# A two-layer graph network on one core: part of layer 0's row fetches moved from indirect DMAs to TensorE

## The chip, the cores and the metric

One core of one Trainium2 chip. The metric is the device time of the kernel in microseconds (us), a median over several runs. The program runs on five engines with their own instruction streams: TensorE (PE in the profile, with PEld for its weight loads), VectorE (DVE), ScalarE (ACT), GpSimd (POOL) and SyncE (SP). They wait for each other by semaphores only, and each engine takes its instructions in the written order.

## The reference

6250 nodes of 96 features, 200000 edges sorted by destination, edge attributes of 96 features. Cut to what matters:

```python
# layer 0: attention over incoming edges
h = x @ W;  a_src, a_dst = h @ att_src, h @ att_dst
e = leaky_relu(a_src[src] + a_dst[dst], 0.2)
e = exp(e - segment_max(e, dst)[dst])
out = segment_sum(h[src] * (e / segment_sum(e, dst)[dst]), dst)
x = layernorm(x + tanh(out + bias))
# layer 1
h = gelu(x @ W_pre + b_pre)
z = x + segment_sum(h[src] * edge_attr, dst)
x = layernorm(x + z + gelu(gelu(z @ W1 + b1) @ W2 + b2))
```

The destinations crowd at low node numbers, so a run of 1024 sorted edges covers few nodes at the start and more at the end.

## The kernel before

Edges are taken in 196 groups of 1024, each as 8 tiles of 128 edges (one edge a partition). Five groups make a round (`SLOTS` = 5 buffers, `u` = 0 to 4), 39 rounds and one last short group. Rounds 0 to 18 are "narrow": a group's destinations are held in a window of 40 nodes (`SLIM`); rounds 19 to 38 are "wide", with 72 (`WIN`). Layer 0 runs all rounds, then layer 1 runs them again; the loop over rounds is `groups`, with the first rounds written out and the others in two hardware loops.

Layer 0, one group `g` in slot `u`:

- SP loads source and destination numbers; POOL then issues one indirect DMA for each of the 8 tiles (L690), which brings 128 rows of `table0` in HBM (98 numbers a row: the node's features, a one, and its source score). A slot's numbers are loaded again once its group is summed, so POOL can run up to about four groups ahead of the rest.
- ACT (`weights`, `away`, `given`) writes the distance of each edge from each node of the window (L747), copies the source scores out of the rows when these have landed (L760, `given`), and takes the exponentials (L777). It calls `given` for the next group ahead of the exponential of this one.
- DVE (`attend`) starts a group at L1328, after `given`: largest score a node (L1298), running maximum with help of PE (L1307 to L1341), rescaling of the sum `acc`, addition of the sum of the group before (L1348), and ends it at L1352.
- PE (`attend`) does, in this order: the first half of group `g`'s weighted sum (L995, four tiles), a transposition and a product that spread group `g+1`'s maximum (L989, L991, which wait for DVE in the middle of its group `g+1`), and the second half of the sum (L995).

After some rounds a "chunk" of 384 finished nodes goes through `middle` (bias, tanh, norm, the projection for layer 1) on all of DVE, ACT and PE, from L1412 to L1406 on DVE. PE does its first product of a chunk (L1024) after the first half of the sum of the round's last group.

Layer 1 already fetches one tile of each group on PE: DVE compares the tile's 128 source numbers with the node numbers of a block (L1494, a matrix of ones and zeros for up to five tiles at a time), and PE multiplies each such matrix with the block's rows, kept in SBUF as three bfloat16 parts (L1080, 288 columns); DVE adds the three parts (L1510). Layer 0 does no such thing: all its tiles come by L690.

## Time and profile before

| | us |
|---|---|
| median of 3 runs (lowest, highest) | 3726.81 (3725.36, 3728.01) |
| profiled execution: time, span | 3727.25, 3725.4 |
| POOL busy | 2782.7 (75% of the span) |
| DVE busy | 2438.7 (65%) |
| PE busy | 2392.9 (64%) |
| ACT busy | 1283.2 (34%) |

The span is the profiler's, from the first instruction to the last; 1.85 us lie around it. Layer 0 takes about the first 1970 us. The granted clock is a share of TensorE's full 2.4 GHz: 0.50 is the lower of its two levels, 1.2 GHz. A busy share is an average over stages with different limits; what each stage waits for is read from the rows below.

### The profile page before, as it was taken

Reading aid. Unit: us, or ns where it says so; the run is one execution under the profiler, and the core shown is the slowest. Engines: PE = TensorE matmul, PEld = TensorE weight load, DVE = VectorE, ACT = ScalarE, POOL = GpSimd, SP = SyncE. Lnnn points to the kernel's source line nnn. Section 1 sums busy time; section 2 is a strip of 40 time slices with the busy share of each in tenths; the row PEclk is TensorE's granted clock in tenths of the full one; section 3 lists DMA queues with packets and bytes.
Section 4 is the critical chain, followed back from the end, with each engine's and each line's share of the span. In section 5 each row is a group of like instructions: output and inputs, shape, how many; then the busy total and the mean of one; then the engine's idle time right before and its main releaser. Section 6 shows DMA issues by size and latency. Waiting matters only on the chain.

```text
span 3725.4 us, 66838 instructions
## 1 busy us (share of the span) xinstructions
PE 2392.9 (64%) x16640; PEld 1946.2 (52%) x16641; DVE 2438.7 (65%) x6240; ACT 1283.2 (34%) x3893; POOL 2782.7 (75%) x2950
## 2 busy tenths in 40 slices
PE   6433343434344444444445988999988989999887
PEld 3333333333333333333334777777776777777775
DVE  7544444444466666566666777777777788888885
ACT  5433343434455555555553111111111211111222
POOL 7777777777777777777775777777777777777776
PEclk7555555555555555555556999999999999999997
DMA  5222222222222222222224443444334443444343
GB/s 101 43 42 42 41 44 42 43 42 43 43 43 44 43 44 43 43 43 45 43 45 98 94 94 90 96 93 94 95 91 95 93 95 91 97 97 96 92 96 69
DMA packets 351632, 254.24 MB, mean 68 GB/s; under 512 B 254126, under 2 KB 279219, under 8 KB 351388
## 3 DMA queue, kind: packets, MB, share of 16 engines
q0 software_dynamic: 94016, 146.16, 19.2%
q1 hardware_dynamic: 242753, 99.71, 11.7%
q10 hardware_dynamic: 14618, 6.14, 0.6%
q14 instruction: 216, 1.76, 0.2%
q8 instruction: 29, 0.48, 0.1%
HBM read 244.43 MB, written 7.25 MB: 68 GB/s over the span
## 4 chain that ended last, share of the span: by engine, by line
POOL 62%; issue 25%; ACT 3%; DVE 3%; DMA 2%; PE 2%; ACTq 1%; DVEq 0%; POOLq 0%; SPq 0%
POOL rows L690 62%; ACT onehot L747 1%; DMA rows<-table,src_i 1%; DMA src_i<-in_src_dram 1%; PE bank L1080 1%; ACT L790 1%; DVE score L1350 0%; ACTq L740 0%; ACT pair L767 0%; DVE hot L1494 0%; PE bank L1029 0%; PE bank L995 0%; DVE newp L1341 0%; DVE cand L1315 0%; DVE cand L1314 0%
## 5 line engine op out<-in xcount | busy, mean ns | idle before, releaser
L690 POOL DMA_INDIRECT rows<-table,src_i x2850 | 2695.8, 946 | 896.1 <-issue 861.4
L1080 PE MATMUL bank<-node,hot 128*128 128x288 bf16 x9310 | 1232.2, 295 | 29.3 <-issue 15.4
L995 PE MATMUL bank<-onehot,rows 128*97 128x72 f32 (+1 forms) x3048 | 585.0, 369 | 812.0 <-ACT onehot L777 812.0
L1080 PEld LDWEIGHTS bank<-node,hot 128*128 128x128 bf16 x9310 | 932.8, 101 | 286.7 <-issue 18.1
L995 PEld LDWEIGHTS bank<-onehot,rows 128*97 128x97 f32 x3048 | 530.8, 281 | 851.4 <-issue 788.9
L1494 DVE TENSOR_SCALAR hot<-node,key 128x642 bf16<-128x642 int16 x1862 | 870.1, 538 | 134.0 <-PE bank L1080 83.1
L900 ACT ACTIVATE pair<-dst_i 128x8 f32<-128x8 int32 x196 | 35.3, 180 | 1174.7 <-DVE rows L1520 909.1
L747 ACT ACTIVATE onehot<-iota,far_dst 128x72 f32 (+1 forms) x1564 | 384.3, 328 | 22.9
L1328 DVE SCALAR_TENSOR_TENSOR other<-onehot,bank 128x576 f32<-128x576 f32 (+1 forms) x196 | 121.8, 621 | 404.8 <-ACT bank L760 333.8
L1067 PE MATMUL bank<-onehot,rows 128*96 128x40 f32 (+1 forms) x3128 | 309.1, 257 | 91.3 <-DVE rows L1525 49.8
L1067 PEld LDWEIGHTS bank<-onehot,rows 128*96 128x96 f32 x3128 | 298.1, 171 | 113.0 <-issue 95.0
L1520 DVE TENSOR_TENSOR rows<-rows,pair 128x672 f32<-128x672 f32 (+1 forms) x196 | 166.6, 850 | 147.4 <-DMA rows<-table,src_i 144.9
L1339 DVE TENSOR_TENSOR score<-score,pair 128x576 f32<-128x576 f32 (+1 forms) x196 | 122.2, 624 | 201.3 <-ACT pair L767 201.2
L991 PE MATMUL bank<-top_diag,ones 40*128 40x40 f32 (+1 forms) x392 | 132.3, 439 | 146.0 <-DVE top_diag L1308 145.3
L991 PEld LDWEIGHTS bank<-top_diag,ones 40*128 40x128 f32 (+1 forms) x392 | 97.9, 310 | 208.8 <-DVE top_diag L1308 207.8
L1298 DVE TENSOR_REDUCE top<-other 128x72 f32<-128x576 f32 (+1 forms) x196 | 192.5, 982 | 6.7
L760 ACT ACTIVATE bank<-rows 128x8 f32<-128x8 f32 x191 | 34.6, 181 | 439.0 <-DMA rows<-table,src_i 439.0
L790 ACT ACT_TABLE_LOAD x119 | 152.7, 1283 | 18.2 <-ACT rowt L811 11.1
L902 ACT ACTIVATE pair<-attr 128x768 f32<-128x768 f32 x196 | 156.2, 797 | 0.0
L769 ACT ACTIVATE bank<-newp 128x72 f32<-128x72 f32 (+1 forms) x196 | 43.4, 221 | 286.0 <-DVE newp L1341 286.0
L1515 DVE TENSOR_TENSOR onehot<-pair,iota 128x576 f32<-128x576 f32 (+1 forms) x196 | 121.0, 617 | 5.4 <-ACT pair L902 5.4
L1350 DVE TENSOR_TENSOR score<-score,bank 128x576 f32<-128x576 f32 (+1 forms) x196 | 120.9, 617 | 1.5
(202 smaller groups left out, 1915.6 us busy)
## 6 DMA issues: line engine op xcount, KB each, us to landing
attr<-in_edge_attr_dram SPq DMA_DIRECT2D x190, 336.0 KB
rows<-table,src_i POOLq DMA_INDIRECT x2850
node<-in_src_dram SPq DMA_DIRECT2D x195, 64.0 KB
attr<-in_edge_attr_dram SPq DMA_DIRECT2D x190, 48.0 KB
dst_i<-in_dst_dram SPq DMA_DIRECT2D x200, 4.0 KB
src_i<-in_src_dram SPq DMA_DIRECT2D x195, 4.0 KB
src_i<-in_src_dram SPq DMA_DIRECT2D x190, 3.5 KB
dst_i<-in_dst_dram SPq DMA_DIRECT2D x190, 3.5 KB
```

What stands on the lines that cost most here:

```text
L690: pool.indirect_dma_start(rows[:, u, j * width:(j + 1) * width], None, table, bass.IndirectOffsetOnAxis(ap=src_i[:, u, j:j + 1], axis=0))\
L747: last = act.activation(wide(onehot[:, u, :], w)[:, j, :], iota[:, bass.ds(lo, w)], ACT.Square, scale=FAR, bias=far_dst[:, u, j:j + 1])
L790: act.activation(unused[:, k:k + 1], zeros[0:1, 0:1], f)
L902: act.activation(p_attr, attr[:, u, :], ACT.Copy).then_inc(e1_fed, 1)
L991: pe.matmul(p_topb[:, 0:w], ones[0:w, :], top_diag[0:w, 0:w], start=True, stop=True).then_inc(t.topb, 1)
L995: last = pe.matmul(total[:, 0:w], rows0(u, it)[:, j, 0:D1], wide(weights, w)[:, j, :], start=j == 0, stop=j == most - 1)
L1067: last = pe.matmul(total[:, 0:w], rows1(u)[:, j, :], wide(hot, w)[:, j, :], start=j == 0, stop=j == most - 1)
L1080: last = pe.matmul(p_got[t], hot[:, c % HOTS, i, t * P:(t + 1) * P], tab[:, a, :, :].rearrange("p k d -> p (k d)"), start=a == 0, stop=a = ...
L1298: v.tensor_reduce(top[:, 0:w], other[:, 0:n * w].rearrange("p (j n) -> p n j", j=n), AX.X, ALU.max)\
L1339: st.step(v.tensor_tensor(by_half(score, w, n), by_half(score, w, n), p_slope(w, n), ALU.max))
L1494: last = v.tensor_scalar(hot[:, c % HOTS, i, :].rearrange("p (r e) -> p r e", r=3), src16[:, :, 0:ROW3], key[:, a:a + 1], None, ALU.is_equal)
L1520: return v.tensor_tensor(rows[:, u, 0:tiles * D], rows[:, u, 0:tiles * D], p_attr[:, 0:tiles * D], ALU.mult)
```

## The change

In layer 0, from round 4 (`FROM0`) on, the last tile of the first groups of a round is no longer gathered by an indirect DMA: two tiles a round in the narrow rounds (slots 0 and 1), one in the wide ones (slot 0). The tiles of round `e` are fetched on PE during round `e-1`, in ten pieces (`ERA0`) of four or five blocks of 128 nodes, two pieces a group:

- In rounds 1 and 2, ACT and DVE split layer 0's table (49 blocks of 98 columns) into three bfloat16 parts, in eight portions of at most seven blocks, one portion a group; they lie in buffers that are idle in layer 0 (`attr`, the end of `x1`, `hot`).
- SP loads the 128 source numbers of each fetched tile, spread over all partitions; ACT shortens them to int16.
- DVE, at the end of each group, marks two pieces (`marks0`): in a narrow round one comparison of 128x256 a block (both tiles together), in a wide round one comparison of 128x640 a piece (five blocks of 128 at once). Two pieces fit in the buffer: a piece is marked when the piece two before it has been multiplied (`q_done`).
- PE, at the end of each group, multiplies the two pieces (`fetch0`): one product of 294 columns for each block and tile, so 20 a group in a narrow round and 10 in a wide one.
- At the end of a round, DVE adds the three parts of each fetched tile into its place in the rows (`taken0`), and ACT's `given` for the next round's first groups waits for that (`q_out`).

Chunks are held back to round 4 at the earliest, which with these edges changes nothing; the chunk's two PSUM banks become one, which frees two banks for the fetched tiles. Its core:

```diff
+BOOKED0 = 2
+FROM0 = 4
+ERA0 = 10
...
-                    for j in range(TILES - (e is e1 and booked(it, u))):
+                    for j in range(TILES - (booked(it, u) if e is e1 else booked0(it, u, ws[0]))):
...
+                if booked0(it, u, w):
+                    act.wait_ge(q_out, it - FROM0 + 1)
                 act.activation(p_src, rows0(u, it)[:, :, D1], ACT.Copy).then_inc(t0.given, 1)
...
+            def fetch0(it, u, c, n):
+
+                pe.wait_ge(q_hot, piece_no(it, u, c) + 1)
...
+                for i, a in enumerate(range(PIECE0[c], PIECE0[c + 1])):
+                    for t in range(n):
+                        last = pe.matmul(p_got0[t], hot0[:, c % HOTS, i, t * P:(t + 1) * P], table0_block(a),
+                                         start=a == 0, stop=a == NB - 1)
...
+                last.then_inc(q_done, 1)
...
                 spread_top(t0, g + 2, ws[1])
                 window_sum(p_acc0, onehot[:, u, :], it, u, range(TILES // 2, TILES), w).then_inc(e0.acc, 1)
+                if in_era(era_at(it, u)):
+                    for c in pieces_at(u):
+                        fetch0(it, u, c, fetched_at(it, u, w))
...
+            def taken0(it, n):
+
+                v.wait_ge(q_done, (it + 2 - FROM0) * ERA0)
+                for k in range(n):
+                    last = v.tensor_reduce(rows0(k, it + 1)[:, TILES - 1, :], p_got0[k].rearrange("p (k d) -> p d k", k=3),
+                                           AX.X, ALU.add)
+                last.then_inc(q_out, 1)
+
+            def marks0(it, u, c, n):
+
+                if c == 0:
+                    v.wait_ge(q_src16, it + 3)
+                if not first_era(it, u) or c >= HOTS:
+                    v.wait_ge(q_done, piece_no(it, u, c) - HOTS + 1)
+                if n == P:
+                    a, b = PIECE0[c:c + 2]
+                    v.tensor_tensor(hot0[:, c % HOTS, 0:b - a, 0:P], src16_0[:, None, 0:P].broadcast_to([P, b - a, P]),
+                                    key[:, a:b, None].broadcast_to([P, b - a, P]), ALU.is_equal).then_inc(q_hot, 1)
+                    return
+                for i, a in enumerate(range(PIECE0[c], PIECE0[c + 1])):
+                    last = v.tensor_scalar(hot0[:, c % HOTS, i, 0:n], src16_0[:, 0:n], key[:, a:a + 1], None,
+                                           ALU.is_equal)
+                last.then_inc(q_hot, 1)
...
+                    if split_step(it, u) is not None:
+                        split_rest0(split_step(it, u))
+                    if u == SLOTS - 1 and in_era(it + 1):
+                        taken0(it, booked_in(it + 1, w))
+                    if in_era(era_at(it, u)):
+                        for c in pieces_at(u):
+                            marks0(it, u, c, fetched_at(it, u, w) * P)
```

PE's stream in the loop of narrow rounds, from the spreading of the next group's maximum (L989, L991) over the second half of a group's sum (L995) to the start of the next group (L1002), before the change:

```order
L989 MATMUL bank<-ident,top 72x128 [waits t0_top]
L991 MATMUL bank<-top_diag,ones 128x40 [waits t0_diag]
L995 MATMUL bank<-onehot,rows 97x40 x4
L1002 ISA
L1002 TENSOR_LOAD win_tab
```

The same place now, in the slot whose second piece reaches over the three buffers of the table (L1148, L1150 and L1154 are L989, L991 and L995 of before; L1168 is `fetch0`, `hot` the matrix of marks and, as a second operand, a part of the table):

```order
L1148 MATMUL bank<-ident,top 72x128 [waits t0_top]
L1150 MATMUL bank<-top_diag,ones 128x40 [waits t0_diag]
L1154 MATMUL bank<-onehot,rows 97x40 x4
L1160 REGISTER_ALU
L1168 MATMUL bank<-attr,hot 128x294 [waits q_hot]
L1168 MATMUL bank<-attr,hot 128x294 x9
L1160 REGISTER_ALU
L1168 MATMUL bank<-attr,hot 128x294 [waits q_hot]
L1168 MATMUL bank<-attr,hot 128x294 x3
L1168 MATMUL bank<-x,hot 128x294 x4
L1168 MATMUL bank<-hot 128x294 x2
```

Twenty products now stand behind the second half of the sum, and so behind a product (L1150) that waits for DVE in the middle of its next group.

DVE's stream in the same loop, at the end of a round's last group, where nothing stood between the group's last instruction and the look at the chunks (L468). L1519 is `taken0`, L1535 the comparisons of `marks0`:

```order
L1519 TENSOR_REDUCE rows<-bank 128x98 [waits q_done]
L1519 TENSOR_REDUCE rows<-bank 128x98
L1526 REGISTER_ALU
L1528 ISA [waits q_src16]
L1535 TENSOR_SCALAR hot<-node,key 128x256 [waits q_done]
L1535 TENSOR_SCALAR hot<-node,key 128x256 x3
L1528 REGISTER_ALU
L1535 TENSOR_SCALAR hot<-node,key 128x256 [waits q_done]
L1535 TENSOR_SCALAR hot<-node,key 128x256 x4
L1454 ISA
```

The comparisons stand so at the end of every group (ten of them, the two reductions at a round's end alone), ahead of the next group's first instruction, and each piece waits for PE (`q_done`).

## Rows read from the trace of the kernel before

**Rows 1.** The page: granted clock in 40 slices, and shares of the chain.

```profile
PEclk7555555555555555555556999999999999999997
...
POOL 62%; issue 25%; ACT 3%; DVE 3%; DMA 2%; PE 2%; ACTq 1%; DVEq 0%; POOLq 0%; SPq 0%
```

**Rows 2.** POOL's groups, 1000 to 1900 us, then 2200 to 3600 (busy, mean ns | idle).

```profile
L690 POOL DMA_INDIRECT rows<-table,src_i x721 | 681.2, 945 | 219.7 <-issue 216.7 <-DMA src_i<-in_src_dram 3.0
...
L690 POOL DMA_INDIRECT rows<-table,src_i x1122 | 1058.9, 944 | 342.0 <-issue 340.2 <-DMA src_i<-in_src_dram 1.8
```

**Rows 3.** Waits, 200 to 900 us (70 groups): us in total, times, longest.

```profile
ACT bank L760 <- DMA rows<-table,src_i: 245.5, 61, 4.5
```

**Rows 4.** Waits, 1000 to 1800 us (80 groups).

```profile
ACT bank L760 <- DMA rows<-table,src_i: 115.5, 44, 3.8
```

**Rows 5.** Timeline of a narrow group, rows landed early (start, us, [idle before]).

```profile
87.44 0.49 DVE L1328 SCALAR_TENSOR_TENSOR other<-onehot,bank 128x320 f32<-128x320 f32 x1 [1.15 <-issue]
...
90.44 1.53 PE L995 MATMUL bank<-onehot,rows 128*97 128x40 f32 x8
...
93.73 0.19 DVE L1352 TENSOR_TENSOR node<-cand,node 128x40 f32 x1
```

**Rows 6.** PE groups by form, 2624.3 to 2628.5 us.

```profile
L1080 PE MATMUL bank<-node,hot 128*128 128x288 bf16 x20 | 5.0, 447 | 0.0
```

**Rows 7.** PE groups by form, 2639 to 2643.9 us.

```profile
L1080 PE MATMUL bank<-node,hot 128*128 128x288 bf16 x42 | 5.3, 286 | 0.0
```

**Rows 8.** Timeline of PE in layer 1.

```profile
2623.87 10.50 PE L1080 MATMUL bank<-node,hot 128*128 128x288 bf16 x65
```

**Rows 9.** Stretches of 2 us: length, PE busy (x), granted clock, DMA.

```profile
2624.00:2626.00 2.00, 2.00 (x10) 0.50 0.22 49
...
2628.00:2630.00 2.00, 2.00 (x15) 0.82 0.42 103
```

**Rows 10.** Timeline of DVE in layer 1.

```profile
2604.95 5.54 DVE L1494 TENSOR_SCALAR hot<-node,key 128x642 bf16<-128x642 int16 x12 [0.22 <-issue]
...
2627.05 0.85 DVE L1406 TENSOR_SCALAR rowt<-rowu,mv,rstd 128x96 f32<-128x96 f32 x3
...
2635.07 1.54 DVE L1510 TENSOR_REDUCE node<-bank 128x96 f32<-128x288 f32 x4
```

**Rows 11.** DVE group by form, 1000 to 1800 us.

```profile
L1333 DVE TENSOR_TENSOR score<-other,bank 128x576 f32<-128x576 f32 x80 | 59.5, 743 | 0.0
```

**Rows 12.** Timeline of wide groups that run late, and a round's turn.

```profile
1338.36 0.75 DVE L1328 SCALAR_TENSOR_TENSOR other<-onehot,bank 128x576 f32<-128x576 f32 x1
...
1342.25 1.51 PE L995 MATMUL bank<-onehot,rows 128*97 128x72 f32 x8
...
1368.02 0.23 DVE L1352 TENSOR_TENSOR node<-cand,node 128x72 f32 x1
...
1371.97 0.76 DVE L1328 SCALAR_TENSOR_TENSOR other<-onehot,bank 128x576 f32<-128x576 f32 x1 [3.73 <-issue]
...
1378.74 0.75 DVE L1328 SCALAR_TENSOR_TENSOR other<-onehot,bank 128x576 f32<-128x576 f32 x1
```

**Rows 13.** Timeline of a chunk after a narrow round.

```profile
868.48 0.19 ACT L760 ACTIVATE bank<-rows 128x8 f32<-128x8 f32 x1 [4.44 <-DMA rows<-table,src_i]
...
870.81 1.59 PE L1024 MATMUL bank<-w0x,colv 97*128 97x97 f32 x6
...
881.03 0.49 DVE L1328 SCALAR_TENSOR_TENSOR other<-onehot,bank 128x320 f32<-128x320 f32 x1 [2.66 <-issue]
```

**Rows 14.** The first instruction of a chunk, 200 to 960 us, then 960 to 2000.

```profile
L1412 DVE COPY colv<-acc x3: 360/362/362, 515.2 to 865.7; 97x384 f32 x3
...
L1412 DVE COPY colv<-acc x12: 360/424/572, 1016.9 to 1918.8; 97x384 f32 x12
```

**Rows 15.** Timeline of DVE: first groups of rounds 19 and 38.

```profile
968.97 0.75 DVE L1328 SCALAR_TENSOR_TENSOR other<-onehot,bank 128x576 f32<-128x576 f32 x1 [3.51 <-ACT bank L760]
...
1928.18 0.75 DVE L1328 SCALAR_TENSOR_TENSOR other<-onehot,bank 128x576 f32<-128x576 f32 x1
```

More of the change, by code:

```diff
@@ L304, in __init__ @@
                 self.w = sem(f"{n}_w")
+        q_src = sem("q_src")
+        q_src16 = sem("q_src16")
+        q_hot = sem("q_hot")
+        q_done = sem("q_done")
+        q_out = sem("q_out")
         h_zero = sem("h_zero")
@@ L389, in x_here, with groups @@
                 eng.wait_ge(s_x[-1], 16)
-        def groups(eng, body, after_round=None, alone=0):
+        def groups(eng, body, after_round=None, alone=0, apart=0):
             def one(it, w, then):
@@ L402, in groups @@
             one(SLIM_ROUNDS - 1, SLIM, WIN)
-            with eng.Fori(SLIM_ROUNDS, ROUNDS - 1) as it:
+            with eng.Fori(SLIM_ROUNDS, ROUNDS - 1 - apart) as it:
                 one(it, WIN, WIN)
-            one(ROUNDS - 1, WIN, WIN)
+            for it in range(ROUNDS - 1 - apart, ROUNDS):
+                one(it, WIN, WIN)
             return body(LAST, ROUNDS, 0, (WIN,))
         def named(it, u, ws):
-            return f"{u}_{ws[0]}_{isinstance(it, int)}_{it is ROUNDS}_{first(it)}_{second(it)}"
+            return f"{u}_{ws[0]}_{it if isinstance(it, int) else 'loop'}"
         due_regs = {}
@@ L417, in due @@
         def due(eng, k, body, packed=None):
+            if isinstance(k, int) and k < HELD:
+                return
             if packed is None:
@@ L558, in body @@
                         return
+                    if not attrs and booked0(it, u, ws[0]):
+                        load_split(g, u, e)
+                        return
                     if g is LAST:
@@ L570, in body, with load_split, load_src0 @@
                             .then_inc(e.attr[u], 16)
-                return body
+                    if not attrs and u == SLOTS - 1 and in_era(era_at(it, u)):
+                        load_src0(it)
+                return body
+            def load_split(g, u, e):
+                cut = P * (TILES - 1)
+                sp.dma_start(src_i[:, u, 0:TILES - 1], src[bass.ds(g * GE, cut)].rearrange("(p j) -> p j", j=TILES - 1))\
+                    .then_inc(e.src[u], 16)
+                sp.dma_start(dst_i[:, u, 0:TILES - 1], dst[bass.ds(g * GE, cut)].rearrange("(p j) -> p j", j=TILES - 1))\
+                    .then_inc(e.dst[u], 16)
+                sp.dma_start(dst_i[:, u, TILES - 1:TILES], dst[bass.ds(g * GE + cut, P)].rearrange("(p j) -> p j", j=1))\
+                    .then_inc(e.dst[u], 16)
+            def load_src0(it):
+                if not first_era(it, SLOTS - 1):
+                    sp.wait_ge(q_src16, it + 2)
+                for k in range(BOOKED0):
+                    sp.dma_start(src_all0[:, k * P:(k + 1) * P],
+                                 src[src_rows(it + 2, k)].rearrange("(p e) -> p e", p=1).broadcast_to([P, P]))\
+                        .then_inc(q_src, 16)
             def load_booked(g, u):
@@ L637, in _ @@
             store_table()
-            groups(sp, load_edges(e0, False), alone=2)
+            groups(sp, load_edges(e0, False), alone=FROM0, apart=1)
             sp.wait_ge(e0.free, GROUPS + SLOTS)
@@ L693, in gather @@
                 return body
-            groups(pool, gather(e0, table0, D2), alone=2)
+            groups(pool, gather(e0, table0, D2), alone=FROM0, apart=1)
             pool.wait_ge(m_st, STORED)
@@ L758, in given, with split0, shorten_src0 @@
                 else:
-                    act.wait_ge(e0.rows[u], gathered(g, it))
+                    act.wait_ge(e0.rows[u], gathered0(g, it, u, w))
+                if booked0(it, u, w):
+                    act.wait_ge(q_out, it - FROM0 + 1)
                 act.activation(p_src, rows0(u, it)[:, :, D1], ACT.Copy).then_inc(t0.given, 1)
+            def split0(k):
+                if k > 0:
+                    act.wait_ge(h_rest, k)
+                    act.activation(table0_part(k - 1)[:, :, 1, :], table0_left(k - 1), ACT.Copy).then_inc(h_mid, 1)
+                if k < len(TABLE0):
+                    if TABLE0[k][2] is flat[2]:
+                        act.wait_ge(e0.free, 2 * SLOTS + SLOTS)
+                    act.activation(table0_part(k)[:, :, 0, :], table0_rows(k), ACT.Copy).then_inc(h_hi, 1)
+            def shorten_src0(it):
+                act.wait_ge(q_src, 16 * BOOKED0 * (it + 3 - FROM0))
+                if not first_era(it, SLOTS - 1):
+                    act.wait_ge(q_hot, (it + 2 - FROM0) * ERA0)
+                act.activation(src16_0, src_all0, ACT.Copy).then_inc(q_src16, 1)
             def weights(g, it, u, ws):
                 w = ws[0]
+                if split_step(it, u) is not None:
+                    split0(split_step(it, u))
+                if u == SLOTS - 1 and in_era(era_at(it, u)):
+                    shorten_src0(it)
                 if g is not LAST and u > 0:
@@ L861, in middle_due @@
                 table_for(ACT.Exp, 3)
-            groups(act, weights, middle_due, alone=2)
+            groups(act, weights, middle_due, alone=FROM0, apart=1)
             rest(act, middle, middle_last)
@@ L1037, in _ @@
             spread_top(t0, 1, SLIM)
-            groups(pe, attend, alone=2)
+            groups(pe, attend, alone=FROM0, apart=1)
             def middle_last(c):
@@ L1467, in _ @@
             v.wait_ge(s_w, 16 * 8)
+            v.tensor_copy(key[:, :], key_i[:, :])
             set_window(0, load_window(0), 0)
-            prev = groups(v, attend, middle_due, alone=2)
+            prev = groups(v, attend, middle_due, alone=FROM0, apart=1)
             left = due_chunks(v, ROUNDS)
@@ L1484, in _ @@
             v.sem_inc(f_var, 1)
-            v.tensor_copy(key[:, :], key_i[:, :])
             def marks(it, c):
```

142 lines of the change are left out of this document (118 added, 24 removed).

## The prediction

> **What bounds the kernel now.** I read the chain of waits first: it lies on POOL for 62%, most of the other 25% being POOL's own gaps between two indirect DMAs [rows 1]. POOL's rows say what one DMA costs: in layer 0 (681.2 + 219.7) / 721 = 1.25 us from one to the next, of which 0.945 busy, with next to no waiting for anything [rows 2]. So a group of 8 tiles takes 10.0 us and a round of 40 takes 50.0. Next, how far the others are from being late: ACT waits for the landed rows 245.5 / 70 = 3.5 us a group in the narrow rounds, but only 115.5 / 80 = 1.4 us in the wide ones [rows 3, 4]. That is all the room for new work on the path from DVE over PE and ACT. Last, the clock: TensorE stands at 0.50, its lower level, through all of layer 0 but its start, and near 1.0 in layer 1, where it is always busy [rows 1].
>
> **What the change takes away.** 15 rounds lose two DMAs, 20 rounds lose one: 50 x 1.25 = 62 us, if POOL stays the bound. Its rounds would then take 38 x 1.25 = 47.5 us (narrow) and 48.7 (wide).
>
> **What it adds to a narrow group.** I take a group whose rows landed early, so that it shows the path alone [rows 5]: DVE starts at 87.44, PE ends the second half of the sum at 90.44 + 1.53 = 91.97, 4.5 us later, and DVE ends the group at 93.92, 6.5 us after its start.
>
> Behind the second half PE now has 20 products of 294 columns. At the lower level 20 of 288 columns were busy for 5.0 us at 447 ns each, so one starts every (5.0 - 0.45) / 19 = 0.240 us [rows 6]; 294 columns make it 0.245. At the full level it is (5.3 - 0.29) / 41 = 0.122, so 0.125 [rows 7]. The 20 then take 19 x 0.245 + 0.45 = 5.1 us, or 2.7 at the full level, and end 9.6 us (7.2) after DVE's start.
>
> DVE's second piece of the next marks needs the buffer that the last ten of these products read, and DVE can't start another group before it. So this is a loop: DVE's start, the maximum over PE, the second half, 20 products, five comparisons, DVE's next start. A comparison of 256 elements isn't in the trace. The one of 642 elements takes 5.54 / 12 = 0.46 us, a like instruction of 96 elements 0.85 / 3 = 0.28 [rows 10]; the bounds are 0.18 (in proportion) and 0.46, and I take 0.30, nearer to the short one. The loop takes 9.6 + 5 x 0.30 = 11.1 us with the clock at its lower level. At the full level DVE's own 6.5 + 10 x 0.30 = 9.5 is the longer part.
>
> Where is the clock? In layer 1 long products began at 2623.87 at the lower level [rows 8], and the clock rose 64% before the end of the stretch 2628 to 2630, at 2628.7, 4.8 us later [rows 9]. A fetch lasts 5.1. So I expect the rise near its end, and sparse work after it, as in all of layer 0, where the clock was down. I take 0.9 us off for the part that is caught: 10.2 us a group (bounds 9.5 and 11.1), against 10.0 before and 9.5 on POOL. The cover of 3.5 us is used up, and PE with DVE set the pace.
>
> **The round's turn.** At the last group, `taken0` waits for the products of the group before, which end at about 9.6 - 0.4 = 9.2 us; two reductions at 1.54 / 4 = 0.39 [rows 10] make it 10.0, nine comparisons 12.7. A turn of the loop leaves DVE idle for 3.7 us (1368.25 to 1371.97) [rows 12]; before, the wait for rows hid it in narrow rounds. Now it stands behind the comparisons: the next group starts between 12.7 (all hidden) and 16.4 (nothing hidden); I take 13.6, since registers and branches can run while comparisons execute. A narrow round is 4 x 10.2 + 13.6 = 54.4 us, 4.4 more than before. Products of 20 a group run in rounds 3 to 17: 15 x 4.4 = +66 us (bounds -37, if POOL paces them, and +156, with 11.1 and 16).
>
> **Chunks in narrow rounds.** There are three [rows 14]. Today the wait for rows hides nearly all of each. When ACT may copy the scores (L760), PE's chunk product starts 2.3 us later and DVE's next group 10.2 after that [rows 13]; ACT now waits for `taken0`, so it is 10.0 + 2.4 + 10.2 = 22.6 us instead of 13.6: 3 x 9.0 = +27 (bounds 0 and 40).
>
> **Wide rounds.** The comparison of 640 elements is a two-operand one; the nearest row has 576 elements in 0.743 us [rows 11], so 0.83; the bounds are 0.46, as for the 642 of [rows 10], and twice my value, as mixed operand types are not in the trace. A late wide group takes 1378.74 - 1371.97 = 6.8 us on DVE and ends its second half 1342.25 + 1.51 - 1338.36 = 5.4 us after the start [rows 12]. Ten products take 9 x 0.245 + 0.45 = 2.65 us, to 8.05; with the second comparison 8.9, by DVE alone 6.8 + 2 x 0.83 = 8.4. I take 8.6. A turn, as above, 8.05 + 0.39 and then between the comparisons' end (10.1) and 3.7 us more: I take 11.9. A turn with a chunk: 8.05 + 0.39 + 2.4 + 10.2 = 21.0. Rounds 19 to 37 took 1928.18 - 968.97 = 959 us [rows 15], with 12 chunks [rows 14]. Now 7 x (34.4 + 11.9) + 12 x (34.4 + 21.0) = 324 + 665 = 989: +30 us. Bounds: POOL's pace, 19 x 48.7 = 926, -33; comparisons at twice the price, 95 x 1.66 more, +190.
>
> **The rest.** The table split adds two subtractions of at most 686 elements, 2 x 0.89 us by the rate of [rows 11], to nine groups of rounds 1 and 2, with copies of the same size on ACT; POOL's lead covers most of it, +3 (bounds 0 and 16). Round 18 has narrow groups with ten products, 8.1 us each by DVE: 4 x 8.1 + 11.6 = 44, -6. The added loads wait in SP's queue behind `e0.free` as others do and are wanted 40 us later; nothing. Layer 1 is not changed; nothing.
>
> Sum: 66 + 27 + 30 + 3 - 6 = +120 us on 3727.25, so 3847; the median of the runs lies 0.4 us under the profiled execution, which doesn't move the figure.
>
> **A rule that speaks against it.** POOL takes 1.25 us a DMA in layer 1 too, beside 49 comparisons a round of the same kind [rows 2]. The Trainium skill (SBUF — State Buffer, "Who interferes with whom") says that DVE instructions such as `tensor_scalar`, in their fast two-port modes, shut GpSimd out of SBUF, so that it can't write DMA descriptors meanwhile. By it the 49 x 0.30 = 14.7 us of comparisons would come on top of POOL's 47.5 and a narrow round would take 62 us. This trace doesn't show it: 1.249 us with the comparisons, 1.250 without.
>
> **Rivals.**
> - POOL keeps the bound (faster). It needs the fetch at the full level and cheap comparisons: by 0.18 a narrow one, DVE's group is 6.5 + 1.8 = 8.3, under 9.5; by 0.46 a wide one it is 7.7, and 7 x 42 + 12 x 51.6 = 913, under POOL's 926. For it: PE gets 20 long products a group, and such work did raise the clock. Against it: the rise took as long as a fetch. It decides once narrow groups fall under 9.0 us. 3727 - 62 = 3665.
> - The clock rises early, comparisons cost what I say: narrow rounds 4 x 9.5 + 11.9 = 49.9, no change there; 3727 + 27 + 30 + 3 - 6 = 3781.
> - The clock stays down and nothing of the turn hides: 4 x 11.1 + 16 = 60.4, +156 in place of +66: 3937.
> - POOL is shut out by the narrow comparisons, 15 x (62.2 - 54.4) = 117 more than my sum: 3964. [rows 2] speak against it.
> - Gains and losses cancel, 3727.
> - That the fetch leaves the DMAs in place can't be: POOL's loop over a narrow round issues 38 instead of 40.
>
> **How the numbers follow.** About 0.2% is what a measurement of this kernel tells from no change. My forecast 0.58; the early rise 0.15; POOL bound 0.14; clock down 0.07; POOL shut out 0.02; no change 0.04. Faster 0.14, same 0.04, slower 0.82. The range leaves out the faster case and the far end: 3722 to 3915. The likeliest case alone is 3810 to 3890.
>
> **What would show it.** In layer 0 of the profile after, POOL should wait for `src_i` loads, that is for free slots, where it waited for nothing. DVE's first comparison of a piece should wait for PE's products some 2 to 3 us a narrow group, the second piece more than the first; the granted clock in narrow rounds should lie between 0.5 and 0.75; narrow groups should start 10.2 us apart and 13.6 at a turn. If ACT still waits for landed rows 2 us a group and POOL for nothing, the loop is shorter than I say and the forecast is wrong. If the wide comparison takes 0.5 us, the +30 goes.

## The result, and the profile after

The changed kernel takes 3814.51 us (median of 8 runs, 3803.27 to 3819.28) against 3726.88 for the kernel before: ratio 1.0229, 95% interval 1.0216 to 1.0243. It is slower by 88 us. The prediction said 3847, so +120, with a range of 3722 to 3915: the right sign, a loss in the stages that it named, and a third too much. Half of the loss in the wide rounds had a cause that no step of it held.

The profiled execution took 3816.06 us, 88.8 more than that of before, so the two traces can be laid side by side. Two rows of the page of the changed kernel, the clock and the chain, answer to [rows 1]:

```profile
PEclk7566666666666656565665899999999999999997
...
POOL 36%; PE 24%; issue 19%; DVE 12%; ACT 4%; DVEq 3%; DMA 2%; ACTq 1%; POOLq 0%; SPq 0%
```

POOL's share of the chain fell from 62% to 36%, PE's rose from 2% to 24%: the chain now runs over PE and DVE in a part of the span. Where, the first instruction of a group on DVE tells (L1328 before, L1547 after). Timeline rows of the kernel before, first groups of rounds 3 and 18, which stand beside rounds 19 and 38 of [rows 15]:

```profile
168.68 0.49 DVE L1328 SCALAR_TENSOR_TENSOR other<-onehot,bank 128x320 f32<-128x320 f32 x1 [4.27 <-ACT bank L760]
...
919.00 0.49 DVE L1328 SCALAR_TENSOR_TENSOR other<-onehot,bank 128x320 f32<-128x320 f32 x1 [3.97 <-ACT bank L760]
```

The same of the changed kernel, first groups of rounds 3, 18, 19 and 38:

```profile
170.45 0.49 DVE L1547 SCALAR_TENSOR_TENSOR other<-onehot,bank 128x320 f32<-128x320 f32 x1 [1.33 <-ACT bank L897]
...
997.42 0.48 DVE L1547 SCALAR_TENSOR_TENSOR other<-onehot,bank 128x320 f32<-128x320 f32 x1
...
1036.81 0.75 DVE L1547 SCALAR_TENSOR_TENSOR other<-onehot,bank 128x576 f32<-128x576 f32 x1
...
2017.66 0.75 DVE L1547 SCALAR_TENSOR_TENSOR other<-onehot,bank 128x576 f32<-128x576 f32 x1
```

The differences of these starts account for the whole:

| stretch | before | after | difference | predicted |
|---|---|---|---|---|
| up to round 3 | 168.7 | 170.5 | +1.8 | +3 |
| rounds 3 to 17 | 750.3 | 827.0 | +76.7 | +93 (66 + 27) |
| round 18 | 50.0 | 39.4 | -10.6 | -6 |
| rounds 19 to 37 | 959.2 | 980.9 | +21.6 | +30 |
| round 38 and layer 1 | 1799.1 | 1798.4 | -0.7 | 0 |

**A narrow round after.** Timeline of DVE and PE in the changed kernel (start, us): one round, from its first group at 330.99 over a late group at 361.01 to the next round's first at 385.41. L1154 is the second half of the sum, L1168 the fetch, L1535 the comparisons, L1519 the reductions.

```profile
330.99 0.49 DVE L1547 SCALAR_TENSOR_TENSOR other<-onehot,bank 128x320 f32<-128x320 f32 x1 [2.42 <-ACT onehot L882]
...
361.01 0.47 DVE L1547 SCALAR_TENSOR_TENSOR other<-onehot,bank 128x320 f32<-128x320 f32 x1
363.87 1.53 PE L1154 MATMUL bank<-onehot,rows 128*97 128x40 f32 x8
365.19 4.98 PE L1168 MATMUL bank<-hot 128*128 128x294 bf16 x20
366.12 0.19 DVE L1571 TENSOR_TENSOR node<-cand,node 128x40 f32 x1
367.89 1.13 DVE L1535 TENSOR_SCALAR hot<-node,key 128x256 bf16<-128x256 int16 x5 [1.57 <-PE bank L1168]
370.22 1.22 DVE L1535 TENSOR_SCALAR hot<-node,key 128x256 bf16<-128x256 int16 x5 [1.21 <-PE bank L1168]
371.21 0.47 DVE L1547 SCALAR_TENSOR_TENSOR other<-onehot,bank 128x320 f32<-128x320 f32 x1
375.39 5.00 PE L1168 MATMUL bank<-hot 128*128 128x294 bf16 x20
380.44 0.83 DVE L1519 TENSOR_REDUCE rows<-bank 128x98 f32<-128x294 f32 x2 [3.33 <-PE bank L1168]
381.19 1.88 DVE L1535 TENSOR_SCALAR hot<-node,key 128x256 bf16<-128x256 int16 x9
385.41 0.49 DVE L1547 SCALAR_TENSOR_TENSOR other<-onehot,bank 128x320 f32<-128x320 f32 x1 [2.34 <-ACT onehot L882]
```

The rows show the loop of the prediction: DVE starts at 361.01, PE's twenty products begin 4.2 us later and take 5.0, DVE's second five comparisons stand behind them, and the next start is at 371.21, 10.2 us on. The turn takes 14.2, and the round 54.4.

**Who waits.** From the table of waits of the changed kernel, 200 to 900 us (us in total, times, longest):

```profile
DVE hot L1535 <- PE bank L1168: 127.3, 100, 1.7
POOL rows L825 <- DMA src_i<-in_src_dram: 85.8, 39, 12.8
ACT bank L897 <- DMA rows<-table,src_i: 14.4, 6, 4.6
```

ACT's waits for landed rows, 245.5 us in [rows 3], are 14.4, and POOL, which waited for next to nothing, now stands 85.8 us waiting for source numbers, that is for free slots. The DMAs saved were no longer what the round waited for.

**Wide rounds after.** POOL's group and DVE's comparisons, 1000 to 1900 us, against [rows 2] (busy, mean ns | idle):

```profile
L825 POOL DMA_INDIRECT rows<-table,src_i x687 | 690.0, 1004 | 210.4 <-issue 207.2 <-DMA src_i<-in_src_dram 3.1
...
L1531 DVE TENSOR_TENSOR hot<-node,key 128x640 bf16<-128x640 int16 x162 | 131.6, 823 | 19.7 <-PE bank L1168 16.3 <-PE bank L1171 0.7 <-issue 0.3
```

The comparison costs what was predicted, 0.823 us for 0.83. What no step of the prediction had is in the row above it: one indirect DMA takes 1.004 us for 0.945 in the mean. The timeline shows which:

```profile
1452.05 0.94 POOL L825 DMA_INDIRECT rows<-table,src_i  x1 [0.30 <-issue]
1453.30 1.78 POOL L825 DMA_INDIRECT rows<-table,src_i  x1 [0.30 <-issue]
1453.44 0.82 DVE L1531 TENSOR_TENSOR hot<-node,key 128x640 bf16<-128x640 int16 x1
1455.38 0.94 POOL L825 DMA_INDIRECT rows<-table,src_i  x1 [0.30 <-issue]
```

The DMA under the comparison is longer by 0.84 us, about the comparison's own length; its neighbours aren't. Between 1100 and 1500 us the 66 DMAs that overlap a comparison of this kind took 1.27 us in the mean, the 237 others 0.944. Not every one of the 66 is held: 29 took less than 1.0 us.

### The profile page after: what moved, and what is told of

It reads as the page before. It is cut to its first block, busy times and chain, and to the rows that moved or that the text cites. A ratio compares the mean times of both kernels' runs of the same rounds, so it can differ in the third digit from the quotient of the medians.

```text
span 3814.3 us, 73732 instructions
## 1 busy us (share of the span) xinstructions
PE 2855.7 (75%) x19100; PEld 2197.5 (58%) x19101; DVE 2761.5 (72%) x7248; ACT 1335.8 (35%) x3956; POOL 2785.1 (73%) x2900
## 4 chain that ended last, share of the span: by engine, by line
POOL 36%; PE 24%; issue 19%; DVE 12%; ACT 4%; DVEq 3%; DMA 2%; ACTq 1%; POOLq 0%; SPq 0%
POOL rows L825 36%; PE bank L1168 11%; PE bank L1154 4%; PE bank L1262 4%; PE bank L1150 2%; DVE other L1547 2%; DVE hot L1535 2%; DVE score L1552 2%; DVEq L1447 1%; ACT onehot L882 1%; DVE top_diag L1490 1%; DVE top_col L1489 1%; DMA rows<-table,src_i 1%; ACT L947 1%; DMA src_i<-in_src_dram 1%
## 5 line engine op out<-in xcount | busy, mean ns | idle before, releaser
L1154 PE MATMUL bank<-onehot,rows 128*97 128x72 f32 (+1 forms) x3048 | 489.4, 328 | 157.2 <-ACT onehot L934 156.7
L1154 PEld LDWEIGHTS bank<-onehot,rows 128*97 128x97 f32 x3048 | 453.9, 241 | 213.0 <-issue 130.0
L1168 PE MATMUL bank<-attr,hot 128*128 128x294 bf16 x1309 | 322.2, 432 | 0.0
L1148 PE MATMUL bank<-ident,top 128*72 128x128 f32 x196 | 70.5, 360 | 308.1 <-DVE top L1480 308.1
L1535 DVE TENSOR_SCALAR hot<-node,key 128x256 bf16<-128x256 int16 x744 | 162.8, 301 | 146.8 <-PE bank L1168 146.6
L1168 PE MATMUL bank<-hot 128*128 128x294 bf16 x1050 | 268.8, 440 | 0.0
L1168 PEld LDWEIGHTS bank<-attr,hot 128*128 128x128 bf16 x1309 | 191.6, 151 | 97.2
L1150 PE MATMUL bank<-top_diag,ones 40*128 40x40 f32 (+1 forms) x392 | 126.5, 422 | 148.7 <-DVE top_diag L1490 148.7
L1148 PEld LDWEIGHTS bank<-ident,top 128*72 128x72 f32 x196 | 26.5, 135 | 334.0 <-DVE top L1480 331.2
L1168 PEld LDWEIGHTS bank<-hot 128*128 128x128 bf16 x1050 | 157.4, 153 | 85.1
L1150 PEld LDWEIGHTS bank<-top_diag,ones 40*128 40x128 f32 (+1 forms) x392 | 93.2, 295 | 196.3 <-DVE top_diag L1490 196.3
L1547 DVE SCALAR_TENSOR_TENSOR other<-onehot,bank 128x576 f32<-128x576 f32 (+1 forms) x196 | 120.9, 617 | 105.5 <-ACT onehot L882 40.6
```

The source lines that it names most:

```text
L1150: pe.matmul(p_topb[:, 0:w], ones[0:w, :], top_diag[0:w, 0:w], start=True, stop=True).then_inc(t.topb, 1)
L1154: last = pe.matmul(total[:, 0:w], rows0(u, it)[:, j, 0:D1], wide(weights, w)[:, j, :], start=j == 0, stop=j == most - 1)
L1168: last = pe.matmul(p_got0[t], hot0[:, c % HOTS, i, t * P:(t + 1) * P], table0_block(a), start=a == 0, stop=a == NB - 1)
L1535: last = v.tensor_scalar(hot0[:, c % HOTS, i, 0:n], src16_0[:, 0:n], key[:, a:a + 1], None, ALU.is_equal)
L1547: st.link(v.scalar_tensor_tensor(wide(other, w, n), wide(onehot[:, u, :], w, n), -1.0, over_window(p_src, w, n), ALU.mult, ALU.add))
```

## The experiments

Two theories go into them. Theory A: in narrow rounds the loop of the prediction sets the pace. Theory C, new from this trace: the wide comparison, which reads two operands from SBUF, keeps POOL from its work.

### Each stage alone

For e1 the fetch ends with round 18; for e2 it begins with round 19. Of the edit, the condition alone is shown; both also write out one narrow round more, round 17, ahead of the loop's end.

```diff
-            return not isinstance(e, int) or FROM0 <= e < ROUNDS
+            return FROM0 <= e < SLIM_ROUNDS if isinstance(e, int) else w == SLIM     # e1
+            return FROM0 <= e < ROUNDS if isinstance(e, int) else w == WIN           # e2, FROM0 = 19
```

e1, expected: 

> The fetch in rounds 4 to 18 alone; the wide rounds gather every tile on POOL, as before the change. Theory A (each stage pays by itself: in narrow rounds the loop from DVE's start over PE's second half, 20 products and five comparisons sets a pace of 10.2 us a group and 14.2 at a turn): rounds 3 to 17 keep their 77 us over before, the table split its 3, round 18 its 11 under; wide rounds go back to 959 us. 3727 + 3 + 77 - 11 = 3796. Rival B (the loss comes from the wide stage, where POOL's DMAs got slower, and the narrow one only shifts waiting): under 3750.

Measured: 3791.64 us (3782.40 to 3793.93), ratio 1.0157, interval 1.0140 to 1.0174. Rounds 3 to 17 took 825.5 us, round 18 took 33.6, rounds 19 to 37 took 959.4. The narrow part loses what it lost in the changed kernel, and the wide part is back where it was. Rival B falls.

e2, expected: 

> The fetch in rounds 19 to 38 alone (one tile a round); narrow rounds gather every tile on POOL. Theory A: 3727 + 3 for the split of the table + 22 for rounds 19 to 37 = 3752; up to 3758 if the lead that POOL had at round 19 is missing. Theory C (the two-operand comparison of 640 elements keeps POOL from its work, 1.31 us a DMA in place of 1.25): the mean of one L825 instruction stays near 1.00 us in the wide rounds and 0.945 in the narrow ones, which have no comparisons here. Rival (POOL is slowed by the traffic or by PE's reads, not by that instruction): some of the 0.06 us is seen in narrow rounds, or it is gone here.

Measured: 3767.63 us (3762.85 to 3773.13), ratio 1.0099, interval 1.0082 to 1.0116: 37 us more than before, over the 25 to 31 expected. Rounds 19 to 37 took 991.7 us, 11 more than in the changed kernel. The two parts alone add to 61 + 37 = 98 us, the change lost 88: the difference lies in round 19, which took 66.2 us in e2 and 54.7 in the changed kernel, where POOL comes to it with full slots; that lead paid for some of the wide loss. The DMA stood at 0.946 us in narrow rounds and 1.014 in wide ones, so its lengthening goes with the wide fetch and is not there without it.

### The narrow loop, changed in three ways

e3: five buffers of marks for two. The buffers take the room of 21 of the table's 49 blocks, so this kernel leaves out their rows and reads others in their place. The wait is shown:

```diff
-                    v.wait_ge(q_done, piece_no(it, u, c) - HOTS + 1)
+                    v.wait_ge(q_done, piece_no(it, u, c) - HOTS0 + 1)      # HOTS0 = 5
```

Expected: 

> Five buffers for marks in place of two, so that no piece of marks waits for the products of the same group; to make room, 21 of the 49 blocks read the table of other blocks, so 21 blocks' rows are wrong while the instructions stay the same in number and size. Theory A: the loop is cut open, a narrow group falls from 10.2 us to PE's or POOL's pace, 9.1 to 9.5, the turn keeps its 14 because the reductions still wait for the last products; a narrow round 50 to 52 in place of 54.5, so 3745 to 3780. Rival (PE's own work at the low clock paces the group: 1.5 + 0.4 + 0.65 + 0.65 + 1.5 + 5.0 = 9.7 us): 3790 or more. Rival (DVE's comparisons alone, 2.1 us a group, are the cost): no change, 3814.

e4: the first piece before the spreading.

```diff
                 window_sum(p_acc0, onehot[:, u, :], it, u, range(TILES // 2), w)
+                if in_era(era_at(it, u)):
+                    fetch0(it, u, pieces_at(u)[0], fetched_at(it, u, w))
...
                 if in_era(era_at(it, u)):
-                    for c in pieces_at(u):
-                        fetch0(it, u, c, fetched_at(it, u, w))
+                    fetch0(it, u, pieces_at(u)[1], fetched_at(it, u, w))
```

Expected: 

> PE multiplies the first of a group's two pieces between the first half of the sum and the spreading of the next maximum, where it waited 2 us a group for DVE; the second piece stays behind the second half. Nothing else changes. Theory A: ten products less in the loop: 4.2 + 2.5 + 1.05 = 7.8, so the group goes to PE's or POOL's pace, 9.3 to 9.5, the turn to 14.2 - 2.4 = 11.8; a narrow round 49 to 50, 15 x 5 = 75 less, and 1 us less in each wide round: 3720 to 3745. Rival (the ten products now stand ahead of the transposition that DVE waits for, and give back what they gain): the group stays at 10 us or more, 3800 to 3830.

e8: products that nobody reads, to keep PE busy.

```diff
+DUMMY = 10
...
+                if in_era(it + 1) and narrow(it, w):
+                    for _ in range(DUMMY):
+                        pe.matmul(bank[6][:, 0:2 * P], table0_block(0)[:, 0:P], table0_block(0)[:, 0:2 * P],
+                                  start=True, stop=True)
                 if u == SLOTS - 1:
                     due(pe, it, middle)
```

Expected: 

> The changed kernel with ten more products of 256 columns a group in the narrow rounds, whose results nobody reads, on PE ahead of the spreading of the next maximum, where PE waited 2 us a group. Theory A with the clock (most of the loop is the 20 products at the lower clock): the granted clock rises and stays near 1.0 in narrow rounds, 20 products take 2.7 us in place of 5.0, the loop is DVE's own 8.6, and the group goes to POOL's 9.5, the turn to 11.5: a narrow round 48 to 49.5, 3717 to 3745 if the wide rounds stay, up to 3790 if they lose what e4's lost. Rival (the clock stays where it was): the ten products take 2.1 us, of which the wait covers 2.0; 3810 to 3830.

Measured: e3 3780.99 us (1.0137, 1.0120 to 1.0154), e4 3782.78 (1.0136, 1.0119 to 1.0153), e8 3727.30 (1.0008, 0.9998 to 1.0018). In the narrow rounds all three won the same: round 19 begins at 947.3, 949.2 and 944.1 us, where it begins at 1036.8 in the changed kernel and at 968.97 before [rows 15]. A narrow round is down to about 48 us in the mean, POOL's pace again. In e4, 280 to 860 us:

```profile
L825 POOL DMA_INDIRECT rows<-table,src_i x458 | 441.4, 964 | 139.6 <-issue 138.7 <-DMA src_i<-in_src_dram 0.9
```

POOL waits 0.9 us for source numbers, where the changed kernel's POOL waited 77.6 in this stretch. Its DMAs took 0.964 us in the mean, for 0.946 before: 12 of the 458 took over 1.2 us, all of them beside narrow comparisons. One of them:

```profile
402.29 2.22 DVE L1536 TENSOR_SCALAR hot<-node,key 128x256 bf16<-128x256 int16 x10
402.79 1.66 POOL L825 DMA_INDIRECT rows<-table,src_i  x1 [0.30 <-issue]
```

PE has all the products still (e3, e4) and even ten more (e8), DVE all its comparisons, and the 88 to 93 us are gone. So neither the products nor the comparisons cost them by themselves; the loop did, in which the engines wait for each other. Its length hangs on two things, the order of the waits and the clock, and the granted clock from 280 to 860 us rose in all three runs: 0.73 in e3, 0.71 in e4 and 0.84 in e8, for 0.66 in the changed kernel.

e3 shows the order by itself, where the clock stayed low. The first group of round 8, timeline and stretch (length, PE busy, clock, DMA share, GB/s):

```profile
418.83 0.49 DVE L1547 SCALAR_TENSOR_TENSOR other<-onehot,bank 128x320 f32<-128x320 f32 x1 [3.04 <-ACT onehot L882]
...
423.15 4.00 PE L1168 MATMUL bank<-attr,hot 128*128 128x294 bf16 x18
...
424.08 2.12 DVE L1535 TENSOR_SCALAR hot<-node,key 128x256 bf16<-128x256 int16 x10
...
426.03 0.48 DVE L1547 SCALAR_TENSOR_TENSOR other<-onehot,bank 128x320 f32<-128x320 f32 x1
...
418.83:426.03 7.20, 5.21 (x23) 0.50 0.26 45
```

The ten comparisons wait for no product, and the group takes 7.20 us at 0.50; the same group took 9.74 at 0.57 in the changed kernel. How much of e3's whole gain is the order's, and how much the clock's, isn't shown.

e4 shows the order in a round's first groups alone (8.02 us at 0.50 in round 8). A later group of that round, near the lower clock:

```profile
433.46 0.49 DVE L1548 SCALAR_TENSOR_TENSOR other<-onehot,bank 128x320 f32<-128x320 f32 x1 [0.43 <-ACT bank L897]
...
438.22 0.28 DVE L1490 TENSOR_REDUCE top_col<-bank 40x1 f32<-40x128 f32 x1 [3.02 <-PE bank L1148]
...
444.42 0.47 DVE L1548 SCALAR_TENSOR_TENSOR other<-onehot,bank 128x320 f32<-128x320 f32 x1
...
433.46:444.42 10.96, 9.77 (x48) 0.53 0.19 41
```

It took 10.96 us at 0.53, where the changed kernel's groups took 10.2 at 0.66: DVE waits 3.02 us for the transposition behind the ten products, as e4's rival said (55.7 us of this wait from 280 to 860 us, 3.3 in the changed kernel). The rival's total is wrong all the same, because most groups didn't run so: of the 39 groups in slots 1 to 3 of rounds 5 to 17, 22 had a mean clock of 0.85 or more, with 7.1 us in the middle; the changed kernel had 2 such groups. So most of e4's gain came with the clock. That this order raises the clock is likely, since e5, e6, e7 and e10 have it and stand at 0.68 to 0.75, but why it does was not tested.

e3's groups were faster than the 9.1 expected, 6.8 to 8.4 us for a round's first two, which already had their rows; its turn stayed at 13 to 16 in plain rounds that don't follow a chunk, as expected, since the reductions still wait.

e8 leaves the order as it was and shows the clock's part. The granted clock from 280 to 860 us (columns: length, PE busy, clock, DMA share, GB/s), and the fetch, in e8:

```profile
280.00:860.00 580.00, 422.42 (x2948) 0.84 0.21 45
...
313.52 2.69 PE L1169 MATMUL bank<-hot 128*128 128x294 bf16 x20
```

With the clock at 0.84 for 0.66, the same twenty products take 2.69 us in place of 5.0, the loop falls under POOL's pace, and adding eight hundred products (ten a group, 80 groups) made the kernel 87 us faster than the changed one, as expected for wide rounds that stay as they are. The changed kernel runs so by itself where the clock is up behind a chunk, in round 14:

```profile
792.13 0.48 DVE L1547 SCALAR_TENSOR_TENSOR other<-onehot,bank 128x320 f32<-128x320 f32 x1
795.47 2.69 PE L1168 MATMUL bank<-attr,hot 128*128 128x294 bf16 x20
799.18 0.48 DVE L1547 SCALAR_TENSOR_TENSOR other<-onehot,bank 128x320 f32<-128x320 f32 x1
...
792.00:799.00 7.00, 4.68 (x39) 1.00 0.25 46
```

There the loop takes 7.05 us instead of 10.2.

But e3 and e4 gave back in the wide rounds most of what they won: from round 19 to round 38 they took 1031 and 1035 us, against 981 in the changed kernel and 959 before. (The 1074 us named in the next expectations run to the end of round 38, 39 us further.) POOL's group in e4, 1000 to 1900 us, and one DMA:

```profile
L825 POOL DMA_INDIRECT rows<-table,src_i x651 | 702.3, 1079 | 198.5 <-issue 198.5
...
1135.87 2.51 POOL L825 DMA_INDIRECT rows<-table,src_i  x1 [0.30 <-issue]
1136.01 1.55 DVE L1532 TENSOR_TENSOR hot<-node,key 128x640 bf16<-128x640 int16 x2
1138.69 0.95 POOL L825 DMA_INDIRECT rows<-table,src_i  x1 [0.30 <-issue]
```

With less to wait for, DVE now often runs its two comparisons on end, and one DMA can be held over both: 2.51 us, the usual 0.95 and 1.55 for the two.

### What holds POOL

e5 is e4 without the wide fetch. Expected: 

> The order of e4 (first piece ahead of the spreading of the maximum) with the fetch in rounds 4 to 18 alone, wide rounds as before the change. In e4 round 19 began at 949 us, 20 before the kernel before; its wide rounds then took 1074 us in place of 959, with 1.08 us a DMA. Theory A and C (that loss belongs to the wide comparison, which keeps POOL from its work): wide rounds are back at 955 to 960 us and a DMA at 0.945: 3731 - 20 = 3711, faster than both kernels; 3700 to 3720. Rival D (POOL has no lead left at round 19 because narrow rounds run at its pace, and that lack is what costs e4 its 54 us more than the changed kernel): 3740 to 3765.

e6 is e4 with one comparison a block in the wide rounds.

```diff
-                if n == P:
-                    v.tensor_tensor(hot0[:, c % HOTS, 0:b - a, 0:P], ..., ALU.is_equal).then_inc(q_hot, 1)
-                    return
                 for i, a in enumerate(range(PIECE0[c], PIECE0[c + 1])):
                     last = v.tensor_scalar(hot0[:, c % HOTS, i, 0:n], src16_0[:, 0:n], key[:, a:a + 1], None,
                                            ALU.is_equal)
```

Expected: 

> e4 with the wide comparison made block by block (five comparisons of 128x128 with a number a partition, the kind of the narrow rounds) in place of one two-operand comparison of 640 elements. Theory C (the two-operand comparison, both operands in SBUF, keeps POOL from its work): a DMA in wide rounds back to 0.95 us from 1.08; the comparisons cost 0.75 to 1.1 a piece for 0.82, so DVE sets a wide pace of 8.4 to 9.0 a group; wide rounds 985 to 1016 us for 1074: 3695 to 3725. Rival (POOL loses to any comparison, or to the fetch's traffic): 1.05 us a DMA or more, 3770 to 3800.

e7 is e4 with one operand moved to PSUM.

```diff
+        p_key = bank[7][:, 0:NB]
...
+                    where = key if isinstance(it, int) and it < SLIM_ROUNDS else p_key
...
-                                    key[:, a:b, None].broadcast_to([P, b - a, P]), ALU.is_equal).then_inc(q_hot, 1)
+                                    where[:, a:b, None].broadcast_to([P, b - a, P]), ALU.is_equal).then_inc(q_hot, 1)
...
+                        v.tensor_copy(p_key, key[:, :]).then_inc(s_v, 1)
```

The node numbers are copied once, in round 18; from round 19 on the comparison reads the copy.

Expected: 

> e4 with the node numbers of the wide comparison read from a PSUM bank instead of SBUF: the same two-operand instruction of 640 elements, one of its operands no longer in SBUF. Theory C with its second half (two operands out of SBUF at once are what shuts POOL out): a DMA back to 0.95 us in wide rounds, the comparison about 0.8 us as it was; wide rounds at DVE's pace, 8.2 a group, 985 to 1005 us: 3695 to 3715. Rival E (it is the kind or the length of the instruction, not where its operands lie): 1.08 us a DMA stays, 3775 to 3790.

e9 has that edit alone, on the changed kernel. Expected: 

> The changed kernel, its order kept, with the node numbers of the wide comparison in a PSUM bank. Theory C: a DMA in wide rounds 0.95 us for 1.005. How much of the changed kernel's wide loss is POOL's: where its wide rounds already run at DVE's pace (45 and 54.6 us in turn, from round 25 on) nothing is won, where they took 58 to 59.5 (rounds 21 and 23) 4 to 5 each: 3800, 3792 to 3808. Rival (all of the wide loss of 22 us is POOL's): 3780 to 3790. Rival (none is): 3812 to 3818.

| | median, us | ratio to before (95%) | rounds 19 to 37, us | wide comparison, operands | mean DMA, 1000 to 1900 us |
|---|---|---|---|---|---|
| e4 | 3782.78 | 1.0136 (1.0119, 1.0153) | 1035 | two, both SBUF | 1.079 |
| e5 | 3698.20 | 0.9926 (0.9909, 0.9942) | 959 | none | 0.945 |
| e6 | 3694.02 | 0.9913 (0.9897, 0.9930) | 954 | one and a number a partition | 0.950 |
| e7 | 3687.32 | 0.9899 (0.9882, 0.9915) | 943 | two, one in PSUM | 0.946 |
| e9 | 3797.22 | 1.0179 (1.0156, 1.0202) | 970 | two, one in PSUM | 0.949 |

e7's rows, in the same views as e4's:

```profile
L826 POOL DMA_INDIRECT rows<-table,src_i x720 | 681.1, 946 | 219.4 <-issue 214.2 <-DMA src_i<-in_src_dram 5.2
L1534 DVE TENSOR_TENSOR hot<-node,bank 128x640 bf16<-128x640 int16 x161 | 125.0, 813 | 0.0
...
1251.34 0.95 POOL L826 DMA_INDIRECT rows<-table,src_i  x1 [0.30 <-issue]
1252.14 1.54 DVE L1534 TENSOR_TENSOR hot<-node,bank 128x640 bf16<-128x640 int16 x2
1252.59 0.94 POOL L826 DMA_INDIRECT rows<-table,src_i  x1 [0.30 <-issue]
```

The same instruction, as long as before (0.813 us), run twice on end beside two DMAs, and both DMAs take 0.95. Of the 174 DMAs that overlap such a comparison from 1000 to 1900 us, the longest took 1.05 us. Nothing but the place of one operand differs in the comparison, so rival E falls, and rival D with e5. The Trainium skill (SBUF — State Buffer, "Who interferes with whom") has a rule that fits: a VectorE instruction with two inputs in SBUF takes the second through the read interface that it shares with GpSimd, and contends with a GpSimd instruction that reads SBUF. The runs agree in all five rows of the table, if the indirect DMA, which has the row numbers `src_i` as an operand, counts as such a reader; which port it waits for, no run shows.

e5, e6 and e7 each beat both kernels, and came out 2, 1 and 8 us below their expected ranges: e5 because its round 19 began at 940.9 already, 28 us before that of the kernel before and not 20; e7 because DVE, with no wait ahead of its comparisons, took 7.8 us a wide group and not the 8.2 taken over from the changed kernel. A part of each miss is not the kernels': the expectations were worked out from e4's time, beside which the kernel before took 3730.97 us, and beside these three it took 3725.05, 5.9 less. e7 is the best of the three: 3687.32 us, 37.7 under the runs of before beside it, and by the two ratios 3.2% under the changed kernel.

e9 says how much of the changed kernel's own wide loss of 21.6 us was POOL's: rounds 19 to 37 took 970 us in place of 981, and rounds 21 and 23, 59.5 and 58.1 in the changed kernel, took 53.0 and 54.4. So 11 of the 22, by one trace of each kernel; what is left of the loss is DVE's pace, 45 to 46 us a round without a chunk and 53 to 55 with one. Its total has a spread of 28 us over four runs, too wide to tell 3797 from 3800; the rounds tell it.

### The clock in wide rounds

e10 is e7 with ten products in PE's wait in the wide rounds, as in e8, in four of a round's five groups.

```diff
+DUMMY = 10
...
+                if u > 0 and in_era(it + 1) and not narrow(it, w):
+                    for _ in range(DUMMY):
+                        pe.matmul(bank[6][:, 0:2 * P], table0_block(0)[:, 0:P], table0_block(0)[:, 0:2 * P],
+                                  start=True, stop=True)
                 pe.wait_ge(t0.w, g + 2)
```

Expected: 

> The version of e7 with ten products of 256 columns a group in the wide rounds, whose results nobody reads, ahead of the first half of the sum, where PE waits 3.1 us for ACT. If the granted clock rises in wide rounds, the second half takes 0.8 us for 1.5, the chunk's products half: 0.7 us a group and 2 a chunk, as long as POOL (48.75 a round) allows: 3670 to 3685. Rival (the clock stays at its lower level, the products fit into the wait): 3685 to 3690. Rival (they delay the sum, and so the buffers that POOL waits for): 3690 to 3710.

Measured: 3686.27 us (0.9895, 0.9879 to 0.9912), e7's time within 1.1 us, although the clock from 1060 to 1900 us rose from 0.50 to 0.69. The forecast of 3670 to 3685 missed by 1. The first rival gave the right time for the wrong reason: the clock did rise, and is worth nothing there, since PE is not what a wide round of e7 waits for. POOL is: its DMAs and their gaps fill the 900 us of e7's row above (681.1 + 219.4).

## Why the prediction was right, and where it was not

- **The bound that goes and the one that comes.** Right. ACT's wait for rows fell from 245.5 us [rows 3] to 14.4, POOL waits for slots, and DVE and PE set the pace of narrow rounds. e3, e4 and e8 each shortened the loop, by its order or with the clock, and gave POOL the pace back.
- **The pace of a narrow group.** 10.2 us predicted, 10.2 measured in the plain rounds, but by three errors that cancel. The comparisons were priced at 0.30 us each, and are: 300 ns is the mean of one (L1535, 300 to 900 us). But they overlap, 1.07 us for five in a row, and the next group starts on the last one's heels, so the loop pays 1.0 and not 1.5. The fetch begins 4.2 us after DVE's start and not 4.5, since products follow each other before the modelled end of the sum. And of the 0.9 us taken off for the clock next to nothing is there: the fetch takes 4.98 to 5.00, the price of the lower level; the clock does rise near its end, as said, and the first half of the next sum has it (0.80 us for 1.53), which is not on the loop.
- **The turn.** 13.6 predicted, 14.2 measured, within the bounds of 12.7 and 16.4: less of the 3.7 us hides behind the comparisons than I took.
- **Plain narrow rounds.** 54.4 predicted; 54.4 to 55.0 measured, 4.3 to 5.2 over before. Rounds 3 and 4 lost 2.0 and 3.9 only, since their fetch had just begun.
- **Chunks in narrow rounds: the term that was mis-sized.** Three chunk rounds with the rounds behind them were to cost 3 x (2 x 4.4 + 9.0) = 53 us; they cost 37.5 (15.5, 11.9 and 10.1). The chunk round itself came out at 63.1 to 63.3, as expected; the round behind it took 47 to 53 us, not 54. The step that failed is "sparse work after it, as in all of layer 0, where the clock was down": a chunk's products and the fetch after it raised the clock, and round 14 ran one group at 1.00 in 7.05 us and the next, at 0.80, in 8.6. The 16 us between 53 and 37.5 are half of the 33 between 3847 and 3814. The loop at the full level was mis-sized too: 9.5 us by DVE's own part, 6.5 + 3.0, where round 14 shows 7.05, with 4.7 for DVE's group and 1.07 for each five comparisons. So the rival "the clock rises early" was priced as no change in narrow rounds, and with the clock up they come to POOL's pace (e8).
- **Wide rounds.** +30 predicted, +21.6 measured, by the wrong shares. Comparison 0.83 (0.823), group 8.6 (7.8 to 8.5 where it waits for nothing), plain turn 11.9 (11.4 to 12.5), chunk turn 21.0 (21 to 22, the last two 18.3): DVE's part was sized well and somewhat high: 10 us of the loss are left in e9. What the sum lacked is POOL's: the 11 us that go when the comparison's operand moves (e9).
- **The rule that speaks against it.** Here the prediction failed in its reasoning. It weighed the lock between DVE and POOL for the comparison of the narrow rounds, whose kind layer 1 already had [rows 2], found it absent, and in the changed kernel this nearly holds: a DMA takes 0.950 us in narrow rounds, for 0.946. It isn't absent altogether. In e4, where DVE often runs ten on end, a DMA takes 0.964 us, which costs some 8 us in 580; why only few of the DMAs beside them are longer stays open. The prediction never asked the same of the two-operand comparison of the wide rounds, which is a different instruction that no row of before showed. The rival "POOL is shut out" had the two engines right, and the instruction and the stage wrong.
- **Setup and round 18.** +1.8 for 3, -10.6 for -6: full slots let round 18 run at DVE's pace from the start. In e8, whose POOL comes to it without them, it took 48.3 us and not 39.4.
- **What would show it.** The waits came as said, but the second piece of marks waits less than the first (1.2 us against 1.6): the first waits for ten products that have just begun, the second only for the rest, five comparisons later.

## What to carry to other kernels

Work moved off the bounding engine is free only where it doesn't close a loop between the engines that take it: look for an instruction that waits for the product of its own output two buffers ago. More buffers shortened that loop at the lower clock already (e3). Half of the work put into a wait that was there (e4) didn't shorten it for most groups where the clock was low, 10.96 us at 0.53 for 10.2 at 0.66, and won where the clock was up. Where a VectorE operation runs beside indirect DMAs, try one of its operands in PSUM, or a number a partition in its place (e7, e6). This loop had two paces, 10.2 and 7.05 us, and which one it fell into decided more than the work in it.

## What was not expected of the hardware

- A comparison with both operands in SBUF could hold an indirect DMA for about its own length: 1.78 us for 0.94, and 2.51 beside two of them. With one operand in PSUM it held none (e7: 1.05 us at most).
- Useless products made a kernel faster: 3814.5 to 3727.3 us with ten more a group (e8), by a clock of 0.84 for 0.66; the same trick in the wide rounds raised the clock too and won nothing (e10).
- Kernels whose pace is the loop scatter: 16 us over the runs of the changed kernel, 11.5 in e1, 28 in e9; those where POOL sets the narrow pace scatter less, 1.3 to 5 us in e4 to e7 and e10, 6 in e3 and 9.6 in e8. The number of runs differs, 4 to 10. That this is the clock, caught in one run more often than in another, is possible from the two paces, but was not shown; e2, which has no narrow loop, scatters by 10 us as well.
